# Moving TensorE's filler matmuls in the first unit of a multi-head attention kernel

**Trace summary.** One profiled execution on the slowest core, in us unless ns is written; L12 is line 12 of the kernel. 1 busy time (PEld: TensorE's weight loads), 2 busy tenths in 40 slices (PEclk: granted clock), 3 DMA queues, 4 the chain that ended last, 5 costly groups with the idle time before them and its releaser, 6 DMA issues.

```text
span 84.3 us, 2363 instructions; the slowest of 8 cores (81.6 to 84.3 us)
## 1 busy us (share of the span) xinstructions
PE 76.4 (91%) x665; PEld 40.4 (48%) x665; DVE 59.5 (71%) x138; ACT 52.4 (62%) x109; POOL 13.6 (16%) x44
## 2 busy tenths in 40 slices
PE   2999799999997999999999999999999899989920
PEld 1356362333333334444444544455555766889910
DVE  3204969997999928989989899875654236644670
ACT  2407676508237719969789699687969692213830
POOL 5500003950010100100100101001060000333300
PEclk9999999999999569999999999999999999999995
DMA  0899527875001200201103000000000000000022
GB/s 0 209 197 281 185 39 118 165 125 113 4 8 23 45 0 2 62 8 27 37 0 64 8 2 0 4 14 0 6 0 8 0 0 0 0 8 0 0 62 62
DMA packets 4455, 3.97 MB, mean 47 GB/s; under 512 B 604, under 2 KB 3932, under 8 KB 4444
## 3 DMA queue, kind: packets, MB, share of 16 engines
q1 hardware_dynamic: 4300, 3.57, 18.9%
q10 hardware_dynamic: 144, 0.26, 1.2%
HBM read 1.84 MB, written 0.26 MB: 25 GB/s over the span
## 4 chain that ended last, share of the span: by engine, by line
PE 78%; DVE 9%; issue 6%; ACT 3%; DVEq 0%; ACTq 0%
PE ps_o L357 17%; PE ps_a L311 16%; PE ps_b L334 8%; DVE neg_max L748 6%; PE ps_a L260 4%; PE ps_b L260 4%; PE ps_m L390 3%; PE ps_o L381 3%; PE ps_b L267 2%; ACT probs L638 2%; PE ps_a L479 2%; PE ps_b L453 2%; PE ps_a L277 1%; PE ps_b L443 1%; PE ps_o L468 1%
## 5 line engine op out<-in xcount | busy, mean ns | idle before, releaser
L748 DVE TENSOR_REDUCE neg_max<-ps_a 128x1 f32<-128x512 f32 x64 | 40.4, 681 | 5.1 <-PE ps_a L311 4.6
L638 ACT ACTIVATE probs<-ps_b 128x512 f32<-128x512 f32 x62 | 33.6, 599 | 8.9 <-PE ps_b L334 6.8
L311 PE MATMUL ps_a<-k_stack,q_stack 64*128 64x512 bf16 x64 | 22.0, 389 | 1.1 <-DVE neg_max L748 0.3
L334 PE MATMUL ps_b<-q_stack,k_stack 64*128 64x256 bf16 x108 | 18.1, 277 | 0.0
L357 PE MATMUL ps_o<-probs,v_ones 128*32 128x256 f32 x224 | 15.9, 402 | 0.0
L311 PEld LDWEIGHTS ps_a<-k_stack,q_stack 64*128 64x128 bf16 x64 | 5.9, 94 | 13.5 <-issue 12.6
L357 PEld LDWEIGHTS ps_o<-probs,v_ones 128*32 128x32 f32 x224 | 6.4, 112 | 5.4 <-issue 3.3
L334 PEld LDWEIGHTS ps_b<-q_stack,k_stack 64*128 64x128 bf16 x108 | 6.2, 95 | 2.7 <-issue 1.3
L942 POOL CAST max_parts<-neg_max 128x8 bf16<-128x8 f32 x7 | 1.3, 189 | 36.1 <-DVE neg_max L748 36.1
L260 PE MATMUL ps_a<-warm 128*128 128x512 bf16 x8 | 3.6, 625 | 1.6 <-DVE warm L704 1.6
L260 PE MATMUL ps_b<-warm 128*128 128x512 bf16 x12 | 4.5, 389 | 0.0
(11 more groups left out here) (134 smaller groups left out, 101.2 us busy)
## 6 DMA issues: line engine op xcount, KB each, us to landing
q_stack<-q_parts SPq DMA_DIRECT2D x14, 64.0 KB, 2.3
k_stack<-k_parts SPq DMA_DIRECT2D x6, 128.0 KB, 3.5
w_int<-ffn_in SPq DMA_DIRECT2D x1, 576.0 KB, 7.9
pick<-pick_in SPq DMA_DIRECT2D x1, 384.0 KB, 5.5
later<-later_in SPq DMA_DIRECT2D x1, 256.5 KB, 6.2
xT<-xT_in ACTq DMA_DIRECT2D x1, 256.0 KB, 3.9
x_rows<-rows_in SPq DMA_DIRECT2D x1, 192.0 KB, 8.0
first<-first_in SPq DMA_DIRECT2D x1, 129.5 KB, 3.7
```

The costliest lines, as they stand in the source:

```text
L311: pe.matmul(ps_a[:, n % BANKS, :], q_stack[rows, half, g, j // 2, P * t:P * (t + 1)], k_stack[rows, p, :], start=True, stop=True).then_inc ...
L334: last = pe.matmul(b_bank(m)[:, HALF * i:HALF * (i + 1)], k_stack[rows, p, k0:k0 + P], q_stack[rows, half, g, j // 2, :], start=True, stop ...
L638: act.activation(probs[:, u % 2, kp, j, :], b_bank(m), ACT.Exp, scale=SCORE_SCALE).then_inc(exp_done, 1)
L748: dve.tensor_reduce(neg_max[:, u % 2, j % 2, at:at + 1], ps_a[:, n % BANKS, :], AX.X, ALU.max, negate=True).then_inc(a_reduced, 1)
```

**Old kernel.**

| what | value |
|---|---|
| time, median of 3 (lowest to highest) | 85.83 us (85.73 to 86.07) |
| the profiled execution's own time | 85.93 us |
| its span on the slowest core | 84.3 us |
| spans of cores 0, 2, 5, 7 | 84.3, 84.0, 84.3, 84.3 us, mean granted clock 0.968 to 0.969 |
| spans of cores 1, 3, 4, 6 | 82.0, 82.0, 81.8, 81.6 us, mean granted clock 0.988 to 0.992 |
| core 7, TensorE busy in 25-26, 26-27, 27-28 us | 0.64, 0.90, 0.81 us |
| core 6, TensorE busy in 24-25, 25-26, 26-27 us | 0.68, 0.81, 0.90 us |
| core 7, start of a filler to start of the next matmul | 0.32 us |
| core 7, step 0: two first scores, then second score, then filler | starts at 19.59, 19.92, 20.23 us |
| busy over the span: TensorE, VectorE, ScalarE | 91%, 71%, 62% |

**Reference program.**

```
qkv = x @ in_w.T + qkv_bias;  q, k, v = split(qkv)       # 16 heads of 8
w   = softmax(q_h @ k_h.T / sqrt(8));  o_h = w @ v_h
x   = layernorm(x + concat(o_h) @ out_w.T + out_b)
x   = layernorm(x + (silu(x @ wg.T) * (x @ wu.T)) @ wd.T)  # weights int / 127, hidden 384
```

**Patch.** The condition with a filler in front of each first score of steps 1 to 3 goes. Instead, a list gives a number of fillers for each of the steps 0 to 6, and they follow that step's second score. The target bank is the same.

```diff
-SPREAD_AT, FILL, WARM_STEPS = 9, 1, (1, 4)
+SPREAD_AT, FILL, FILL_STEPS = 9, 1, (2, 2, 2, 1, 1, 1, 1)
...
             for m in range(WIDE_FROM):
                 u, s = divmod(m, TILES)
                 for i, n in enumerate(range(scored_by(m), scored_by(m + 1))):
-                    if WARM_STEPS[0] <= m < WARM_STEPS[1]:
-                        keep_warm_in(ps_o[:, :], 1)
                     score_a(n)
                     if (m, i) == FIRST_SHIFT_AT:
                         turn_shift(1, (shift_filled[0], 2))
...
                 score_b(m)
+                if m < len(FILL_STEPS):
+                    keep_warm_in(ps_o[:, :], FILL_STEPS[m])
```

**Effect.** The edit saved 1.2% of the run time.

| what | before | after |
|---|---|---|
| time, median of 4 (lowest to highest) | 85.78 us (85.70 to 86.07) | 84.69 us (84.57 to 85.09) |
| the profiled execution's own time | 85.93 us | 85.09 us |
| spans of the cores, shortest to longest | 81.6 to 84.3 us | 82.0 to 83.5 us |
| mean granted clock of the cores, lowest | 0.968 | 0.989 |

The ratio of the times is 0.9875, with a 95% interval of 0.9836 to 0.9915: 1.09 us less.

What follows compares the result with a forecast made beforehand. On late cores VectorE's row maxima bound the first scores, then TensorE at 1.2 GHz the weighing. Removing the clock fall saves 1.36 us, fillers cost about 0.0: 85.83 - 1.36 + 0.0 = 84.5 us, range 84.2 to 85.9.

Steps and rivals of the forecast that it cites:

- The price of the fall: Late cores, first to second group of weighing: lag grows from 1.42 to 2.78 us, so the low clock costs 1.36 us.
- Those cores are late, and the early ones kept their clock through weighing that started sooner: Cores 0, 2, 5, 7 against early cores, whose weighing started 1.42 us sooner and whose clock held.
- 0.6 us more of full-array work: Last three fillers, in the thin stretch: as much work as early cores had then, so the fall probably vanishes.
- The cost of the fillers is 0 to 0.1 us, as the reductions pace everything and three score banks keep VectorE fed: Loop steps with two fillers: at most 1.28 us of TensorE against 1.25 of reductions, so 0 to 0.1 us cost.
- The sum: Whole kernel: 85.83 - 1.36 + 0.0 = 84.5 us; about 85.8 if the fall stays.
- The way to slower that was named: One filler from the fourth step on: clock falls earlier on all cores, another 1.36 us, 87.2 us; chance of slower 0.12.

**Why the prediction was right, and the term that was mis-sized.**

The change moved the zero-data filler matmuls of TensorE from in front of the first scores of steps 1 to 3 to behind the second scores of steps 0 to 6. Steps are those of the loop; the early fillers are those of steps 0 to 2, the late ones the four of steps 3 to 6. The time fell from 85.78 to 84.69 us (ratio 0.9875, 0.9836 to 0.9915); 84.5 us had been forecast, with a range of 84.2 to 85.9.

**The main cause is the granted clock of TensorE.** Before, it fell to 0.50 (1.2 GHz) for 3.4 us on four of eight cores, 9.1 to 9.3 us after the first turn of the maxima (a group of four matmuls just before the loop, from which times are counted here), after a stretch in which TensorE was 64 to 90% busy waiting for VectorE's maxima. Those cores took 65.67 to 65.83 us from that turn to the end, the others 64.34 to 64.40. After, no core has the fall. With the four fillers of steps 3 to 6 left out of the changed kernel the clock fell again, on seven of eight cores, and the time was 85.75 us; with these four alone added to the kernel before it held on all cores, and the time was 84.94 us, where the kernel before took 85.94. By the Trainium skill ("TensorE: Matmul & The Clock Gate", Part 1, "What's actually happening"), the array's clock is gated by how busy the engine has been, between a half and a full state, and this watch runs free of the kernel's start. The trace agrees: the two levels are 0.50 and 1.00, and with the late fillers out the falls began 7.9 to 9.35 us after the first turn of the maxima, elsewhere on each core.

**The price of the fall, forecast at 1.36 us,** was read from two cores as a lag that grew from 1.42 to 2.78 us. Over all eight it is 65.74 - 64.37 = 1.37 us (the means of the two groups). That step held for the kernel before. It is no fixed price: with the late fillers left out of the changed kernel a fall of 3.4 us, mostly an earlier one, cost 0.9 to 1.5 us against the core whose clock held.

**"Those cores are late, and the early ones kept their clock through weighing that started sooner"** was a weak step, though what followed from it came out. Being late goes together with the fall only in that one execution: with the late fillers out, a core whose first turn came as early as 17.36 us lost the clock, for 6.8 us. In 13 further executions of the kernel before, two to seven cores lost it, not always the same ones. The "0.6 us more of full-array work" that was to tell late cores from early ones came from no row: the three added fillers of steps 4 to 6 are 0.96 us at 0.32 us each, and one core that kept its clock had TensorE as thinly used in the 3 us before its weighing (0.68, 0.81 and 0.90 busy) as one that lost it had around the fall (0.64, 0.90 and 0.81). What picks the cores stays open. The fillers took the fall away on all of them.

**"The cost of the fillers is 0 to 0.1 us, as the reductions pace everything and three score banks keep VectorE fed"** was the term mis-sized. It measured 0.12 us to the end of the span (64.37 to 64.49) and 0.23 us to the first weighing (9.83 to 10.06), as the sum of two larger terms of opposite sign. That they cancel in part is luck: the forecast named the first without giving it a value, and did not have the second.

- A gain of 0.20 us. Once the fillers no longer stand between them, the two first scores of a step run side by side, and the reductions, which had looked back to back, go faster: 16 in 9.80 us against 10.00. With the late fillers left out, the one core whose clock held started the weighing after 9.63 us. With the late fillers in place the early ones are worth about the same: after 10.06 us in the changed kernel, 10.27 with the early fillers where they were before. That it is the running side by side that does it was not tried by itself.
- A loss of 0.43 us (9.63 to 10.06). TensorE takes its work in order. In step 3 it reaches the second turn of the maxima early, waits 0.40 us for GpSimd's split, and then runs a second score and a filler before the next first score; VectorE, out of scores, idles for 0.41 us. Put one first score later, the turn costs nothing: the idle time is gone, the weighing starts after 9.55 us, and the kernel takes 84.29 us. The wait for GpSimd is not enough by itself, since it stands in the kernel without late fillers too, where VectorE has no such gap. Nor is it needed: the four late fillers added to the kernel before put the weighing off by 0.44 us (9.83 to 10.27), with an idle time of VectorE of 0.42 us and no wait for GpSimd. The filler of step 3 right behind the turn and the second score is what the kernels with the gap share; that filler left out alone was not tried. Where the 0.23 us at the first weighing shrink to 0.12 at the end was not traced either.

**The sum.** 1.37 - 0.12 = 1.25 us would be the gain of the slowest core, and 1.09 was measured. The rest, 0.16 us, is no more than the start of the slowest core varies (the first turn of the maxima came at 18.62 us before and at 19.01 us after in the two profiled executions), and the median of the kernel before differs by as much between 4 executions (85.78 us) and 13 later ones (85.94); the traces at hand do not settle it.

**The way to slower that was named**, a clock that falls earlier because the steps are too thinly filled, at 87.2 us, did not come. A loss of that size exists with fewer fillers, and not quite as described: with those of steps 0 to 2 left out, all eight cores lost the clock 4.5 to 6.0 us after the first turn, in one stretch of 6.8 us, and the time was 86.95 us.

**What to carry to other kernels.**

Where one engine paces a stretch and TensorE runs beside it with gaps, look at the granted clock of all cores there and in the stretch behind it: here a fall cost 1.37 us, and one filler of 512 columns in each of four steps prevented it. Place such fillers where TensorE would wait for the pacing engine, and not in front of a matmul for which that engine will soon be waiting; then look at the pacing engine's row for a new break. Here 0.4 us was given back where a small matmul, a second score and a filler stood together in front of the next first score. Count from an event inside the core, not from the start of the span, when cores start at different moments.

**What the hardware showed that was not expected.**

- Matmuls of an all-zero tile, whose results nobody reads, hold the clock: four of them (a start-to-start distance of 0.32 us each) decided between 85.94 and 84.94 us.
- The clock fell with no single idle time of TensorE above 0.41 us before it: the busy shares of the last 1 us windows were 0.64 to 0.90 on one core before the change, and 0.73 to 0.78 on one core with the early fillers left out. On a core of before with 0.68 to 0.90 it held.
- A fall lasted 3.4 us on the cores of before, but 6.8 us on one core without the late fillers, although TensorE counts as fully busy in the windows from 26 to 32 us there, and 6.8 us on all eight cores without the early fillers.
